# One shared tile for the odd field of layers 1 and 2, and one GpSimd operation for a chunk's low parts

**Trace summary.** The page is one execution under the profiler, slowest core; times in us unless marked ns, Lnnn a source line. Parts: engine busy times, 40 slices in busy tenths (PEclk is TensorE's granted clock), DMA queues, the critical chain, the costliest instruction groups (busy, mean ns, idle before and its releaser), DMA issues.

```text
span 2549.0 us, 26634 instructions
## 1 busy us (share of the span) xinstructions
PE 2407.9 (94%) x8848; PEld 1575.7 (62%) x8848; DVE 2324.0 (91%) x1749; ACT 1430.8 (56%) x1689; POOL 2050.8 (80%) x1812
## 2 busy tenths in 40 slices
PE   0499999999999999999999999999999999999998
PEld 0265666666666566666666666666666657566665
DVE  1399999999999999999999999999999999999996
ACT  1155555556565565565555555555656556556554
POOL 7578888888888888888888888888888888866654
PEclk9899999999999999999999999999999999999998
DMA  3888888988988888988988988898898898888771
GB/s 94 203 211 226 205 226 209 221 217 215 225 203 221 213 208 217 221 218 209 224 213 213 227 203 225 210 221 214 218 224 206 226 220 205 215 221 216 205 174 42
DMA packets 120823, 527.95 MB, mean 207 GB/s; under 512 B 21390, under 2 KB 47134, under 8 KB 80289
## 3 DMA queue, kind: packets, MB, share of 16 engines
q1 hardware_dynamic: 100684, 521.08, 80.9%
q0 software_dynamic: 19968, 5.15, 2.6%
q10 hardware_dynamic: 32, 0.01, 0.0%
HBM read 518.29 MB, written 57.68 MB: 226 GB/s over the span
## 4 chain that ended last, share of the span: by engine, by line
PE 51%; DVE 30%; issue 11%; DMA 6%; POOL 2%; SPq 1%; ACT 0%; DVEq 0%; POOLq 0%; ACTq 0%
PE z L675 19%; DVE prod L578 17%; DVE low L594 11%; PE z L691 10%; PE z L685 9%; PE z L684 9%; DMA xs<-copies 4%; DVE pp L586 2%; POOL emb L372 1%; PE side L656 1%; DMA rows_dram<-scratch 1%; PE side L650 1%; PE side L652 1%; PE side L651 1%; DMA x_rot<-rows_dram 1%
## 5 line engine op out<-in xcount | busy, mean ns | idle before, releaser
L385 POOL TENSOR_TENSOR low<-prod,high 128x512 fp32r<-128x512 f32 x1024 | 1298.3, 1291 | 339.5 <-ACT high L509 321.9
L513 ACT ACTIVATE high<-pp 128x1024 fp32r<-128x1024 f32 x512 | 525.5, 1026 | 497.0 <-DVE pp L586 494.1
L509 ACT ACTIVATE high<-prod 128x1024 fp32r<-128x1024 f32 x512 | 541.9, 1058 | 345.0 <-DVE prod L578 335.2
L372 POOL DMA_INDIRECT emb<-in_tbl,ids_sb x624 | 594.8, 953 | 134.8 <-issue 101.8
L594 DVE TENSOR_TENSOR low<-pp,high 128x1024 fp32r<-128x1024 f32 x512 | 623.2, 1217 | 2.2 <-ACT high L513 2.2
L578 DVE TENSOR_TENSOR prod<-xa,y 128x1536 f32<-128x1536 f32 x256 | 447.7, 1749 | 99.3 <-PE z L675 82.3
L684 PE MATMUL z<-high,w1h 128*128 128x512 f32 x1024 | 514.2, 502 | 1.8 <-ACT high L509 1.8
L684 PE MATMUL z<-high,w2h 128*128 128x512 f32 x1024 | 507.0, 495 | 0.0
L578 DVE TENSOR_TENSOR prod<-xs,y 128x1536 f32<-128x1536 f32 x256 | 447.4, 1747 | 8.9 <-DMA xs<-copies 8.8
L675 PE MATMUL z<-prod,w0f 128*128 128x512 f32 x896 | 401.0, 596 | 18.5 <-DVE prod L578 18.5
L685 PE MATMUL z<-high,w1l 128*128 128x512 f32 x1024 | 403.7, 394 | 0.0
(11 more groups left out here) (46 smaller groups left out, 1778.0 us busy)
## 6 DMA issues: line engine op xcount, KB each, us to landing
xa<-copies SPq DMA_DIRECT2D x128, 1280.0 KB, 16.8
xs<-copies SPq DMA_DIRECT2D x128, 1280.0 KB, 10.8
x_rot<-rows_dram SPq DMA_DIRECT2D x63, 1638.0 KB
copies<-scratch SPq DMA_DIRECT2D x128, 320.0 KB
x_rep<-rows_dram SPq DMA_DIRECT2D x63, 234.0 KB
emb<-in_tbl,ids_sb POOLq DMA_INDIRECT x624
rows_dram<-scratch SPq DMA_DIRECT2D x16, 480.0 KB, 22.3
scratch<-x_t SPq DMA_DIRECT2D x16, 256.0 KB, 8.4
```

What stands on the lines that cost most here:

```text
L372: nc.gpsimd.indirect_dma_start(emb[:, n % 2, f * D:(f + 1) * D], None, tables[f], bass.IndirectOffsetOnAxis(ids_sb[:, n % 2, f:f + 1], 0)) ...
L385: ins = nc.gpsimd.tensor_tensor(low[:, k % RING_L, i], prod[:, k % RING_S, nf + i], high[:, k % RING_H, i].bitcast(FP32), ALU.subtract)
L509: nc.scalar.activation(high[:, k % RING_H, 0:np_], prod[:, k % RING_S, nf:nf + np_], ACT.Copy).then_inc(high_p, 1)
L513: nc.scalar.activation(high[:, k % RING_H, np_:np_ + nd], pp[:, 0:nd], ACT.Copy).then_inc(high_d, 1)
```

**Timings so far.**

| | before |
|---|---|
| median of 3 runs | 2546.31 us (2544.57 to 2547.71) |
| the profiled execution: its time, its span | 2550.8 us, 2549.0 us |
| TensorE busy | 2407.9 us (94%) |
| VectorE busy | 2324.0 us (91%) |
| GpSimd busy | 2050.8 us (80%) |
| ScalarE busy | 1430.8 us (56%) |
| mean granted TensorE clock | 0.992 |
| bytes moved by DMA | 527.95 MB, mean 207 GB/s |

**Computes.**

```python
x0 = xk = e                                   # (2048, 39, 16)
for idx, (W, b) in enumerate(params):         # W: (39, 39 or 64, 128)
    z = relu(einsum('bhd,bkd,hks->bsd', x0, xk, W) + b)
    if idx != 2:
        xk = z[:, :64]; direct.append(z[:, 64:])
    else:
        direct.append(z)
logit = sum(concatenate(direct, axis=1), axis=-1)
h = concatenate([logit, dense_ctx], axis=1)
y = relu(relu(h @ W_top1 + b_top1) @ W_top2 + b_top2) @ W_top3
```

**Modification.** Tile 19 of layers 1 and 2 becomes one tile. Its lower half holds field 19 with layer 2's input for the slot before, its upper half field 19 with layer 1's input of this slot (layer 1's weights for fields 19 and 39 change places to fit). It is multiplied once a slot, in layer 2's last chunk, and contracted with layer 2's weights into layer 2's bank and with layer 1's weights into layer 1's. ScalarE writes its input in two extra reads of a bank, and two small loads bring its field values. Layer 1's last chunk has three P tiles, one D tile and no full one. GpSimd subtracts all P tiles of a chunk in one operation.

```diff
-CHUNKS += [(2, 5 * c, 1, 2, 2) for c in range(4)]
-CHUNKS += [(1, 5 * c, 1, 2, 2) for c in range(4)]
+CHUNKS += [(2, 0, 1, 2, 2), (2, 5, 1, 2, 2), (2, 10, 1, 2, 2), (2, 15, 1, 2, 1)]
+CHUNKS += [(1, 0, 1, 2, 2), (1, 5, 1, 2, 2), (1, 10, 1, 2, 2), (1, 15, 0, 3, 1)]
...
+def shares(t):
+    return t % STEPS == LAST[2]
...
-        xs = sb("xs", [128, 10, C])
+        xs = sb("xs", [128, ODD - 10, C])
+        x_odd = sb("x_odd", [128, C])
+        y_odd = sb("y_odd", [128, C])
...
+            def load_odd(s):
+                if s > 0:
+                    sp.wait_ge(mult_d, d_chunks((s - 1) * STEPS + LAST[2]))
+                for a, g in enumerate((s - 1, s)):
+                    if 0 <= g < SLOTS:
+                        rows = copies[g // 4, g % 4, 0:COPIES, ODD * C:(ODD + 1) * C].unsqueeze(1)
+                        sp.dma_start(x_odd[a * HALF:(a + 1) * HALF], rows.to_broadcast([COPIES, HALF // COPIES, C])
+                                     ).then_inc(odd_in, 16)
...
             def low_part(t):                                   # GpSimd
-                for i in range(np_):
-                    ins = nc.gpsimd.tensor_tensor(low[:, k % RING_L, i], prod[:, k % RING_S, nf + i],
-                                                  high[:, k % RING_H, i].bitcast(FP32), ALU.subtract)
-                ins.then_inc(low_p, 1)
+                nc.gpsimd.tensor_tensor(low[:, k % RING_L, 0:np_], prod[:, k % RING_S, nf:nf + np_],
+                                        high[:, k % RING_H, 0:np_].bitcast(FP32), ALU.subtract).then_inc(low_p, 1)
...
+            def read_odd(layer, g):                            # ScalarE
+                bank = z[instance(layer, g) % 2]
+                rows = slice(HALF, S) if layer == 0 else slice(0, HALF)
+                before = (g + layer - 1) * STEPS + LAST[2]
+                if before >= 0:
+                    act.wait_ge(mult_d, d_chunks(before))
+                to = y_odd[HALF:S] if layer == 0 else y_odd[0:HALF]
+                nc.scalar.activation(to, bank[rows], ACT.Relu, bias=bias[rows, layer:layer + 1]).then_inc(odd_read, 1)
...
             def multiply_d(t):                                 # VectorE
+                if nd:
+                    a, b = operands(t, nf + np_, nd)
+                    ins = nc.vector.tensor_tensor(pp[:, 0:nd], a, b, ALU.mult)
+                if shares(t):
+                    s = t // STEPS
+                    dve.wait_ge(odd_in, 16 + 32 * s - 16 * (s == SLOTS))
+                    dve.wait_ge(odd_read, 2 * s + (s < SLOTS))
+                    ins = nc.vector.tensor_tensor(pp[:, nd], x_odd[:], y_odd[:], ALU.mult)
+                ins.then_inc(mult_d, 1)
...
             def contract(t):                                   # TensorE
-                begin, end = j == FIRST[layer], j == LAST[layer]
+                begin, end = j == FIRST[layer] and layer != 1, j == LAST[layer]
...
+                if shares(t):
+                    h = high[:, k % RING_H, np_ + nd]
+                    pe.wait_ge(high_d, d_chunks(t))
+                    if s > 0:
+                        nc.tensor.matmul(bank, wh[2][:, SPLIT[2].index(ODD)], h, start=False, stop=False)
+                        nc.tensor.matmul(bank, wl[2][:, SPLIT[2].index(ODD)], h, start=False, stop=False)
+                    if s < SLOTS:
+                        next_bank = z[instance(1, s) % 2][:]
+                        if instance(1, s) >= 2:
+                            pe.wait_ge(layer_read, instance(1, s) - 1)
+                        nc.tensor.matmul(next_bank, wh[1][:, SPLIT[1].index(ODD)], h, start=True, stop=False)
+                        nc.tensor.matmul(next_bank, wl[1][:, SPLIT[1].index(ODD)], h, start=False, stop=False)
```

More of the change, by code:

```diff
@@ L22 @@
 T12 = 20
+ODD = T12 - 1
 T0 = 7
 CHUNKS = [(0, 0, 3, 0, 0), (0, 3, 2, 0, 0), (0, 5, 2, 0, 0)]
-CHUNKS += [(2, 5 * c, 1, 2, 2) for c in range(4)]
-CHUNKS += [(1, 5 * c, 1, 2, 2) for c in range(4)]
+CHUNKS += [(2, 0, 1, 2, 2), (2, 5, 1, 2, 2), (2, 10, 1, 2, 2), (2, 15, 1, 2, 1)]
+CHUNKS += [(1, 0, 1, 2, 2), (1, 5, 1, 2, 2), (1, 10, 1, 2, 2), (1, 15, 0, 3, 1)]
 STEPS = len(CHUNKS)
@@ L53, with parts @@
          for n in range(3)}
+for _n in (1, 2):
+    SPLIT[_n].append(ODD)
 FULL = {n: [first + i for layer, first, nf, np_, nd in sorted(CHUNKS) if layer == n for i in range(nf)]
         for n in range(3)}
+def shares(t):
+    return t % STEPS == LAST[2]
 def has_chunk(t):
     late = CHUNKS[t % STEPS][0] == 2
-    return 0 <= t and late <= t // STEPS < SLOTS + late
+    return 0 <= t and (late and not shares(t)) <= t // STEPS < SLOTS + late
+def parts(t):
+    layer, first, nf, np_, nd = CHUNKS[t % STEPS]
+    return (layer, first, nf, np_, nd) if t >= STEPS or layer != 2 else (layer, first, 0, 0, 0)
 def column(t):
@@ L76 @@
 chunks = counted(has_chunk)
-d_chunks = counted(lambda t: has_chunk(t) and CHUNKS[t % STEPS][4])
-p_chunks = counted(lambda t: has_chunk(t) and CHUNKS[t % STEPS][3])
+s_chunks = counted(lambda t: has_chunk(t) and sum(parts(t)[2:4]))
+d_chunks = counted(lambda t: has_chunk(t) and parts(t)[4] + shares(t))
+p_chunks = counted(lambda t: has_chunk(t) and parts(t)[3])
 def layer_at(t, steps):
@@ L97, in instance @@
     t = (g + (layer == 2)) * STEPS + LAST[layer]
-    return sum(has_chunk(s) for s in range(t + 1) if s % STEPS in LAST.values()) - 1
+    return sum(has_chunk(s) and column(s) >= 0 for s in range(t + 1) if s % STEPS in LAST.values()) - 1
 def x_steps(n):
@@ L172, in build @@
         total = {n: sb(f"total{n}", [128, C]) for n in ("01", "2")}
-        half_sum = sb("half_sum", [128, 256])
         logits = {n: sb(f"logits{n}", [128, 128]) for n in ("01", "2")}
@@ L220, in build @@
         xs_in = [sem(f"xs_in{c}") for c in range(2)]
+        odd_in = sem("odd_in")
         x0_ready = sem("x0_ready")
@@ L230, in build @@
         hidden = {n: sem(f"hidden{n}") for n in (1, 2)}
+        odd_read = sem("odd_read")
         layer_read = sem("layer_read")
@@ L241, in x_tiles @@
         def x_tiles(g, c):
-            return xs[:, 5 * c - 10:5 * c - 5] if c > 1 else xa[:, g % 2, 5 * c:5 * c + 5]
+            return xs[:, 5 * c - 10:min(5 * c + 5, ODD) - 10] if c > 1 else xa[:, g % 2, 5 * c:5 * c + 5]
         @block.sync
@@ L289, in load_rot @@
             def load_rot(g):
-                sp.wait_ge(mult_s, chunks((g - 1) * STEPS + LAST[0]))
+                sp.wait_ge(mult_s, s_chunks((g - 1) * STEPS + LAST[0]))
                 rows = rows_dram[g // 4, g % 4]
@@ L300, in load_x @@
                     t = (before + 1) * STEPS + FIRST[2] + c
-                    sp.wait_ge(mult_s, chunks(t))
+                    sp.wait_ge(mult_s, s_chunks(t))
                     if CHUNKS[t % STEPS][4]:
@@ L305, in load_x @@
                     sp.wait_ge(copies_out[g % 4], (g // 4 + 1) * 16 * 2)
-                rows = copies[g // 4, g % 4, :, 5 * c * C:5 * (c + 1) * C]
-                sp.dma_start(x_tiles(g, c), rows.unsqueeze(1).to_broadcast([2 * COPIES, HALF // COPIES, 5 * C])
+                rows = copies[g // 4, g % 4, :, 5 * c * C:min(5 * c + 5, ODD) * C].unsqueeze(1)
+                sp.dma_start(x_tiles(g, c), rows.to_broadcast([2 * COPIES, HALF // COPIES, rows.shape[-1]])
                              ).then_inc(xs_in[c - 2] if c > 1 else xa_in[g % 2][c], 16)
+            def load_odd(s):
[6 more added lines that the diff above has]
+                                     ).then_inc(odd_in, 16)
             def load_ids(n):
@@ L338, in _ @@
             copy_rows(0, 0)
-            for c in range(4):
+            load_x(0, 0)
+            load_odd(0)
+            for c in range(1, 4):
                 load_x(0, c)
@@ L361, in _ @@
                     load_x(g + 1, 1)
+                load_odd(g + 1)
                 if g + 2 < SLOTS:
@@ L376, in low_part @@
             def low_part(t):
-                _, _, _, np_, _ = CHUNKS[t % STEPS]
+                _, _, nf, np_, _ = parts(t)
                 pool.wait_ge(high_p, p_chunks(t))
@@ L382, in low_part @@
                 k = chunks(t) - 1
-                nf = CHUNKS[t % STEPS][2]
-                for i in range(np_):
-                    ins = nc.gpsimd.tensor_tensor(low[:, k % RING_L, i], prod[:, k % RING_S, nf + i],
-                                                  high[:, k % RING_H, i].bitcast(FP32), ALU.subtract)
-                ins.then_inc(low_p, 1)
+                nc.gpsimd.tensor_tensor(low[:, k % RING_L, 0:np_], prod[:, k % RING_S, nf:nf + np_],
+                                        high[:, k % RING_H, 0:np_].bitcast(FP32), ALU.subtract).then_inc(low_p, 1)
             def add_up(name, g):
@@ L398, in add_up @@
                     pool.wait_ge(added[name], 3 * n + 3)
-                    nc.gpsimd.tensor_tensor(half_sum[:], total[name][:, 0:256], total[name][:, 256:512],
+                    half_sum = direct[name]
+                    nc.gpsimd.tensor_tensor(half_sum[:, 0:256], total[name][:, 0:256], total[name][:, 256:512],
```

(83 more changed lines are left out.)

**Outcome.** Change in run time: +7.2%.

| | before | after |
|---|---|---|
| median | 2547.01 us (4 runs) | 2731.19 us (4 runs, 2728.26 to 2733.16) |
| the profiled execution: its time, its span | 2550.8 us, 2549.0 us | 2729.91 us, 2728.1 us |
| TensorE busy | 2407.9 us (94%) | 2439.6 us (89%) |
| VectorE busy | 2324.0 us (91%) | 2406.3 us (88%) |
| GpSimd busy | 2050.8 us (80%) | 2063.4 us (76%) |

The kernel is slower: the ratio is 1.0722, with a 95% interval of 1.0703 to 1.0740, or 184 us. The forecast was 2598 us, between 2555 and 2628; the direction is right, the size is three and a half times the 52 us that it gave.

What follows compares the result with a forecast made beforehand. VectorE was taken to set the pace through layers 2 and 1, waiting only at the slot's turn. A 0.9 us later turn in 64 slots made about 62 us, taken as 52 where TensorE is full: 2598 us, from 2555 to 2628.

Steps and rivals of the forecast that it cites:

- the turn of the slot: From layer 1's last chunk to the next slot's layer 2: said to come 0.9 us later in each of 64 slots.
- the shared tile's own VectorE product: The shared tile's one multiplication on VectorE: said to add under 0.1 us a slot.
- VectorE's saved microsecond: Layer 1's last chunk: about 1.1 us taken from VectorE after the first product, where it then only waits longer.
- Both halves of the sum: At the turn: GpSimd ends 0.45 us after the old last release; four matmuls instead of two add another 0.45 us.
- The three tiles: GpSimd's one operation in layer 1's last chunk: about 3.5 us, at 2.2 ns per element and 0.17 us fixed.
- Slack: Extra ScalarE reads, three added matmuls less one full tile, and small loads: said to cost nothing, falling into slack.
- The strongest way to the other side: TensorE's lost tile and VectorE's saved 1.1 us set the pace, GpSimd ending in time: about 2490 us; faster 0.13.

**Why the prediction had the direction but missed the size.**

**Main cause.** The shared tile's product reads both inputs, x_odd and y_odd, from SBUF, and so it cannot run while GpSimd's subtraction reads SBUF: it took 2954 ns instead of about 690 ns, on VectorE, which sets the pace in that part of a slot. With its second operand taken from PSUM and nothing else changed (which leaves out the odd field's part of layer 1, but no operation), the kernel fell from a ratio of 1.0722 to one of 1.0154 against the kernel before: 145 of the 184 us lost. The direction didn't hang on this: at 1.0154 the kernel was still slower, for the reason that the prediction gave, the turn of the slot.

**The step that failed.** The prediction said that the shared tile's own VectorE product adds under 0.1 us a slot. It costed it by its size, as one more operation with a small fixed part; even by size it is 0.16 us, as in layer 2's last chunk products of 696 and 690 ns (512 elements each) stand where one of 1229 ns (1024 elements) stood. All other products of VectorE have one operand in PSUM, so no row of the kernel before showed what a product with two SBUF inputs does beside GpSimd. The wait for GpSimd, which the prediction had put at nothing, added 2.26 us a slot, 145 us in 64. The product ended 0.55 to 0.57 us after GpSimd's subtraction in all 64 slots after the first, took 0.70 us where GpSimd had nothing to subtract, and 0.69 us beside a running GpSimd once one operand lay in PSUM. The Trainium skill, page "SBUF — State Buffer", section "Who interferes with whom", says that a VectorE instruction with two SBUF inputs contends with a GpSimd instruction that reads SBUF, and the traces agree, by the numbers just given. The Trainium skill, page "SBUF — State Buffer", section "Summary: rules for kernel authors", says that of the two the one which issues second is blocked until the first has finished. By the records that fits 37 of the 64 slots; in the other 27 the product was recorded as started 0.1 to 0.6 us ahead of the subtraction and yet ended after it.

**The slot's turn was sized rightly.** The turn is the passage from the first product of layer 1's last chunk to layer 2's first product in the next slot. The prediction said that VectorE's saved microsecond in layer 1's last chunk falls into a wait, because TensorE cannot start layer 0 before GpSimd's three tiles are there, and that layer 2's first product comes 0.9 us later. It came 0.85 us later: 11.26 against 10.41 us from the chunk's first product. Both halves of the sum came out: the last low part ended 0.38 us later, and the rest, with more matmuls behind it, was 0.47 us longer, where the prediction had 0.45 for each. The three tiles took 3488 ns against the 3.5 us reckoned from the operations of 256 and 512 elements. With the product's wait removed, what stayed was 37.5 us, less than the 58 us of 64 turns of 0.9 us and than the 52 us forecast. The usual slot rose by 0.91 us, but every fourth, mostly 38.2 us long before, only to 38.6, so that the mean slot rose by 0.69 us. And the kernel's start and end, outside of the 62 slots counted, took 7.7 us less than before (128.33 against 132.16 us ahead of them, 69.6 against 73.5 us behind them), which the prediction had not looked at.

**Slack.** The added ScalarE reads, the three added matmuls and the small loads were said to fall into slack. With the product's operand in PSUM the kernel had all of these, and of the 0.91 us that its usual slot took more than before the turn was 0.86: together with the product itself they cost 0.05 us a slot outside the turn. With two instead of three GpSimd tiles in layer 1's last chunk as well, the kernel still had the reads and the loads, though not the added matmuls, and took 2516.31 us, 1.4% less than the kernel before (ratio 0.9859, 0.9843 to 0.9876). So these two cost less than the tile saved. No run took each of them out by itself.

**The strongest way to the other side.** It was named as VectorE's saved time counting after all, with about 2490 us, if GpSimd ended in time. The run with two GpSimd tiles in that chunk, in which GpSimd and VectorE end together, shows that this way is real: there the turn took 9.51 us in a usual slot. In the kernel as changed it was closed by the third GpSimd tile.

**The merge.** GpSimd's single operation for two tiles did nothing in the kernel before (ratio 0.9999, 0.9989 to 1.0008). Beside the shared product the kernel was faster without it: with one operation a tile again, the changed kernel took 2694.69 instead of 2731.19 us, although three single operations made the turn longer (11.54 against 11.27 us, medians of the slots). In 22 of 64 slots VectorE got its turn between two operations; in 14 the product came only after the pair, which is a matter of rhythm, so how much of the gain is the shorter operation isn't shown.

**What to carry to other kernels.**

Before an operand of a VectorE operation moves from PSUM to SBUF, look at what GpSimd runs at that time: with two SBUF inputs beside a GpSimd subtraction the product took 2954 ns here instead of 690, and with GpSimd's operations merged it was longer than with single ones (2954 against 2138 ns). A record that is longer than its size with no idle time before it is the sign; compare it with an operation of the same size and other operands. And work taken off the busiest engine ahead of a point where it waits counts only if what it waits for ends sooner too: the turn took 11.26 us with three GpSimd tiles, 9.51 with two, and 10.41 before.

**What the runs showed of the hardware that was not expected.**

The wait for GpSimd lies inside the product's record: the waits view lists no wait of VectorE on GpSimd at all, and shows instead that ScalarE waited for L638 (129 us in the 1500 us between 500 and 2000). It also works the other way: a lookup that GpSimd starts while the product at last runs takes 1.23 instead of 0.96 us (in 56 slots; with the product's operand in PSUM no lookup took more than 1.09 us), and a pair of subtractions between which the product gets in takes 2.99 instead of 2.53 us. A lookup that is under way seems to hold up the product in some cases (one product recorded at 1241.78, 0.41 us into a lookup and 0.56 us ahead of the subtraction, still waited for all of that subtraction) and not in others (one recorded at the same moment as a lookup, at 1234.83 in the run with single operations, took 0.73 us). No run here separates the two.
